# A graph network of four layers: the last three additions of a chunk's sums by node, before or behind the multiplication of the next chunk's messages

## The diff under test

In layers 1 to 3 the additions of groups 4 to 6 of chunk c-1, with their wait for the third part of its sums, stand behind the multiplication of the messages of chunk c in VectorE's order. Nothing else is changed, and the waits of the other engines are as they were.

```diff
                 dve.wait_ge(fac_exp, gpast(l, c))
                 ts(factor[0:1, 2 * H:3 * H], factor[0:1, 2 * H:3 * H], 1.0, None, ALU.subtract).then_inc(fac_less, 1)
-                if prev:
-                    dve.wait_ge(summed[2], past(l, c - 1))
-                    add_sums(l, c - 1, win, 4, GR)
                 dve.wait_ge(wgt_turned, gpast(l, c))
                 tt(msg[:, b, :, 0:MW].rearrange("p k (h f) -> p k h f", h=H),
                    G[:, b, :, 0:MW].rearrange("p k (h f) -> p k h f", h=H),
                    ps_wgt.rearrange("p (h k) -> p k h", h=H).unsqueeze(3).to_broadcast([P, K, H, FW]),
                    ALU.mult).then_inc(messages, 1)
+                if prev:
+                    dve.wait_ge(summed[2], past(l, c - 1))
+                    add_sums(l, c - 1, win, 4, GR)
```

## The computation

```python
e = leaky_relu(a_s[src] + a_d[dst], 0.2)          # one score per edge and head
m = segment_max(e, dst); p = exp(e - m[dst])
z = segment_sum(p, dst)
out = segment_sum(h[src] * (p / z[dst])[:, :, None], dst)
x = layernorm(x + f(out))                          # f: bias, skip or batch norm, by layer
```

## The kernel as it stood

| | before |
|---|---|
| time, median of 3 runs | 8652.97 us (8648.08 to 8656.19) |
| time of the profiled execution | 8654.92 us |
| its span | 8653.2 us |
| PE busy | 6047.6 us (70%) |
| DVE busy | 5776.1 us (67%) |
| ACT busy | 1459.0 us (17%) |
| POOL busy | 6252.1 us (72%) |
| mean granted clock of TensorE | 0.805 |

### Its profile

One profiled execution on the slowest core, in us unless ns is written; L12 is line 12 of the kernel. 1 busy time (PEld: TensorE's weight loads), 2 busy tenths in 40 slices (PEclk: granted clock), 3 DMA queues, 4 the chain that ended last, 5 costly groups with the idle time before them and its releaser, 6 DMA issues.

```text
span 8653.2 us, 132043 instructions
## 1 busy us (share of the span) xinstructions
PE 6047.6 (70%) x36775; PEld 5416.6 (63%) x36776; DVE 5776.1 (67%) x14006; ACT 1459.0 (17%) x5767; POOL 6252.1 (72%) x6595
## 2 busy tenths in 40 slices
PE   6777777777667666766677677676666676667765
PEld 6777777776566666656566666666655665666664
DVE  4433333335777777777777777777777777777777
ACT  2222222223211111111121111111111111111112
POOL 5777777775677777777567777777756777777774
PEclk8888888888788888888767777877877878787776
DMA  4222222222344434434344444444433444444342
GB/s 120 80 79 79 81 78 79 81 79 68 120 120 124 120 121 121 124 121 120 92 121 121 121 120 124 120 121 121 123 99 118 120 122 123 121 120 124 120 121 75
DMA packets 479314, 943.46 MB, mean 109 GB/s; under 512 B 195734, under 2 KB 311717, under 8 KB 479005
## 3 DMA queue, kind: packets, MB, share of 16 engines
q0 software_dynamic: 206336, 462.61, 21.6%
q1 hardware_dynamic: 272630, 478.62, 15.5%
q10 hardware_dynamic: 296, 1.65, 0.1%
HBM read 914.96 MB, written 27.41 MB: 109 GB/s over the span
## 4 chain that ended last, share of the span: by engine, by line
POOL 52%; issue 26%; DMA 7%; DVE 7%; PE 6%; ACTq 1%; DVEq 1%; ACT 1%; SPq 0%; POOLq 0%
POOL G L586 50%; DMA G<-rows,idx 5%; PE ps L777 2%; DMA idx<-in_src 1%; ACTq L969 1%; DVE msg L1376 1%; DVEq L1249 1%; PE ps L750 1%; DVE acc L1275 1%; PE ps L753 1%; ACT shared L941 1%; PE ps L789 1%; DVE acc L1638 1%; POOL rstd L626 0%; DVE shared L1367 0%
## 5 line engine op out<-in xcount | busy, mean ns | idle before, releaser
L586 POOL DMA_INDIRECT G<-rows,idx x6448 | 6111.7, 948 | 2044.0 <-issue 1925.7
L731 PE MATMUL ps<-msg,memb 128*128 128x136 f32 (+2 forms) x12896 | 2429.0, 368 | 774.2 <-DVE msg L1376 774.2
L731 PEld LDWEIGHTS ps<-msg,memb 128*128 128x128 f32 x12896 | 2344.6, 272 | 810.5 <-issue 408.1
L1275 DVE TENSOR_TENSOR acc<-acc,ps 128x136 f32 (+2 forms) x3472 | 1013.6, 292 | 587.7 <-DVE acc L1275 339.0
L1193 DVE TENSOR_TENSOR memb<-rel,ps 128x768 f32<-128x768 f32 x1488 | 1007.3, 724 | 182.5 <-PE ps L731 182.1
L750 PE MATMUL ps<-shared,membT 128*128 x3224 | 743.0, 317 | 493.7 <-DVE msg L1288 447.4
L777 PE MATMUL ps<-shared 128*104 128x128 f32 x4836 | 771.6, 310 | 308.8 <-ACT shared L941 306.3
L750 PEld LDWEIGHTS ps<-shared,membT 128*128 128x128 f32 x3224 | 577.6, 224 | 540.1 <-issue 540.1
L777 PEld LDWEIGHTS ps<-shared 128*104 128x104 f32 x4836 | 643.0, 192 | 393.4 <-ACT shared L941 347.0
L777 PE MATMUL ps<-membT,shared 128*104 128x128 f32 x4836 | 687.3, 289 | 232.4 <-ACT shared L941 209.7
L1288 DVE TENSOR_TENSOR msg<-G,ps 128x512 f32<-128x512 f32 x496 | 280.2, 585 | 771.7 <-PE ps L753 432.7
(11 more groups left out here) (190 smaller groups left out, 5552.0 us busy)
## 6 DMA issues: line engine op xcount, KB each, us to landing
membT<-rel_all SPq DMA_DIRECT2D x186, 832.0 KB
shared<-rel_all SPq DMA_DIRECT2D x186, 832.0 KB
G<-rows,idx POOLq DMA_INDIRECT x6448
shared<-marks_all SPq DMA_DIRECT2D x372, 156.0 KB
shared<-in_edge_attr SPq DMA_DIRECT2D x124, 256.0 KB
shared<-in_edge_attr SPq DMA_DIRECT2D x124, 160.0 KB
rows<-msg SPq DMA_DIRECT2D x36, 288.0 KB, 2.7
idx<-in_src SPq DMA_DIRECT2D x496, 6.5 KB
```

The source lines that it names most:

```text
L586: nc.gpsimd.indirect_dma_start(G[:, b, t, 0:rows[l].shape[1]], None, rows[l], bass.IndirectOffsetOnAxis(idx[:, b, t:t + 1], 0)).then_inc(g ...
L731: last = mm(ps_sum[k // 2][:, 0:width], memb[:, b, k * P:(k + 1) * P], msg[:, b, k, 0:width], start=k % 2 == 0, stop=k % 2 == 1 or k == K - 1)
L1275: tt(a, a, ps_sum[g][:, 0:width], ALU.add).then_inc(added[g], 1)
```

## Expected

The prediction took POOL's serial row gathers to bound layers 1 to 3. Only the uncovered sums at each layer's end were added, 3 times 1.0 us: 8653 + 3 = 8656, say 8655 us, range 8644 to 8670.

## Timing with the edit

Slower: a run takes 2.1% more time than it did.

| | before | changed |
|---|---|---|
| time, median | 8653.42 us (8648.08 to 8658.21, 8 runs) | 8831.11 us (8828.93 to 8834.92, 8 runs) |
| ratio | | 1.0206, 95% interval 1.0194 to 1.0217 |
| span of the profiled execution | 8653.2 us | 8828.8 us |
| mean granted clock of TensorE | 0.805 | 0.772 |

The kernel became 178 us slower, 0.48 us for each of the 372 chunks of layers 1 to 3. The forecast was 8655 us, no change beyond 0.2%.

A forecast was written before the change was run, and what follows sets the result against it.

The forecast's parts named there:

- The kernel is bound by POOL, so an earlier message product gives almost nothing: Layers 1 to 3: POOL issues gathers serially; its 17 waits for the message product in 1000 us sum to 5.2 us.
- The change removes no work, and what it costs is the time of the three additions: VectorE, layers 1 to 3: no work is saved; the three additions take about 1.3 us together, 0.44 us apart.
- The product can start at most 0.37 us earlier, and PE's sums of the same chunk start 1.0 us later: Product's weights were ready at 5021.36, its start was 5021.73; PE's sums (L731) would start near 5024.75, not 5023.77.
- The later scans are swallowed by the wait for PE, and the next product is on time: VectorE's next scans start up to 1.0 us later, absorbed by its 2.2 us a chunk wait for PE at L1331.
- POOL has 1.0 us of slack, and keeps it: Layer 2: product ends at 5023.72, POOL's next chunk begins at 5024.74; this 1.0 us was expected to remain.
- The way to the other side: Later sums push the product past POOL's slack, 0.3 us for 186 chunks, about 8709 us; chance of slower 0.07.

## Looking back

### Why the prediction was wrong

The main cause, shown: moving the three additions brought a register load of 1.6 us into the open on VectorE. Together with the wait for the weights that the additions used to fill, it made VectorE's round longer than the 16.25 us that POOL's 13 gathers take (0.95 us each and 0.30 us between them). With the load hidden again behind a product of 1.88 us, the additions left where the change put them, the kernel took 8672.92 us and not 8831.11. With the load in the open and the additions in their old place it took 8672.34 us. With neither it took 8655.48 us. Either part alone costs 17 us. Both together cost 176 to 178 us. About as much shows in longer gathers: POOL was busy for 6265.8 and 6272.9 us with one part, and for 6252.1 us before. What made them longer was not isolated.

In the changed kernel POOL has to wait for VectorE: its first gather of a chunk starts 0.78 or 0.79 us after the message product that frees its buffer in 119 of 122 chunks of layer 1, in 65 of layer 2 and in 86 of layer 3. In the kernel before it did so in one chunk of the three layers.

The step that failed is that the next message product would be on time, since VectorE's delay of at most 1.0 us would be swallowed by its wait for PE. The sum had no term for the load on VectorE's queue, 1.6 us a chunk. With it the delay would have come to 2.6 us, against 2.2 us of wait that could swallow it.

Point by point:

- **The kernel is bound by POOL, so an earlier message product gives almost nothing.** Right for the kernel before: its gathers stood 0.3 us apart, one chunk in 16.28 us. But this says nothing of how near the next engine is to the same limit.
- **The change removes no work, and what it costs is the time of the three additions.** This is the term that was left out. No instruction was added or removed (132043 in both), but the cost of one was uncovered. The register load (1.03 or 1.63 us on VectorE's queue) had run under the message product, which lasts 2.0 us. Behind the additions, the last of which lasts 0.3 us and waits for the one before, the load starts at 5011.81 and VectorE has nothing to do from 5011.98 until 5013.49. The prediction costed only instructions that the engine itself executes. The timeline of the engine doesn't list the load. In the kernel before, the chain of waits has nothing but gathers around the chunk that the prediction read, and over the whole span it gives the load's line 1%.
- **The product can start at most 0.37 us earlier, and PE's sums of the same chunk start 1.0 us later.** The mechanism was right. In the changed kernel the sums start 1.15 us after the end of the product (5010.88 to 5012.03); before, 0.05 us after it (5023.72 to 5023.77). That hold of PE is not the cause of the loss: with the load hidden again the sums start just as late (1.22 us after the product, as a median, in both kernels), and the kernel took 8672.92 us. Taking the hold away made things worse: with PE's waits taken apart by PSUM bank, so that the sums start 0.06 us after the product, the kernel took 8951.23 us.
- **The later scans are swallowed by the wait for PE, and the next product is on time.** This step failed. The wait was there, and the additions alone asked for 0.75 us a chunk, less than the 1.0 us that was allowed for them. But the load asked for more than they did. The wait was also sized by its total, 2.2 us a chunk in the stretch that was read and 2.1 over the three layers. Of it, 0.42 us can't be given: that is what is left at the run scan (L1331) in the changed kernel (157.5 us in 371 waits). The table below shows what VectorE had and what was asked of it.
- **POOL has 1.0 us of slack, and keeps it.** The slack was read at the wrong gather. It was taken from the end of the product (5023.72) to the gather at 5024.74. That one is the last of its chunk: from the first gather of layer 2 on, 481 = 37 x 13 have started by 5009.70, and 494 = 38 x 13 by 5025.90. The next chunk begins with the gather at 5025.98, 2.26 us after the product. Where POOL truly waits, the gather starts 0.78 us after the product has ended, in each of the 82 chunks of layer 1 between 2600 and 4000 us of the changed kernel (0.78 or 0.79 us). The slack in the chunk that was read was therefore 2.26 less 0.78, 1.5 us. As a median over layer 2 it was 2.8 us. This term was too small, and POOL did not keep it: a round of VectorE that is too long takes from the slack in every chunk until nothing is left.
- **The way to the other side** was named: the product passes POOL's slack. It was priced at 56 us, with the later sums as the reason and in half of the chunks. POOL did come to wait for the product, but because of the load beside the additions, and in nearly every chunk of layer 1.

The count of gathers (L586) in the kernel before, from the first one of layer 2 on, in brackets, and the first gather of the next chunk:

```profile
4407.00:5009.70 602.70, 455.99 (x481) 0.77 0.41 122
4407.00:5025.90 618.90, 468.26 (x494) 0.78 0.41 122
```

```profile
5025.98 0.94 POOL L586 DMA_INDIRECT G<-rows,idx  x1 [0.30 <-issue]
```

Idle time of VectorE by the instruction that it stands ahead of, us in all (372 chunks), from the waits of the whole span. What differs is the place of the additions and that of the load:

| | first scan, L1319 | run scan, L1331 | message product | next chunk's first instruction, L1300 ("issue") | time |
|---|---|---|---|---|---|
| kernel before | 99.6 | 794.6 | 2.5 | 1.6 | 8655.48 |
| additions moved, load hidden | 44.8 | 549.6 | 243.0 | 40.0 | 8672.92 |
| additions in place, load in the open | 2.5 | 297.1 | 2.6 | 625.8 | 8672.34 |
| changed kernel: both | 2.6 | 157.5 | 276.1 | 582.3 | 8831.11 |

What VectorE could give in the kernel before is what the first two columns lost until the changed kernel: 99.6 less 2.6, plus 794.6 less 157.5, is 734 us, or 1.97 us a chunk. The two parts ask for 276.1 less 2.5, plus 582.3 less 1.6, which is 854 us, or 2.30 us a chunk. The load alone asks for 1.68 us and the additions alone for 0.75 us, both below 1.97. Only together do they overdraw, by 0.32 us a chunk on average. The measured loss is 0.48 us. The sum goes by averages over three layers, and what makes up the difference was not isolated.

The loss is largest in layer 1, where a chunk went from 16.28 to 17.06 us, against 16.50 and 16.65 us in layers 2 and 3. VectorE has more work there: in the stretches from which these times come it is busy for 12.8 us a chunk in layer 1, and for 12.1 and 12.2 us in the other two. That is most of the difference between the layers. PE's clock may add to it in some chunks. The timeline of the changed kernel in layer 1:

```profile
3026.72 0.52 PE L789 MATMUL ps<-ident,shared 104*1 104x104 f32 x4 [2.29 <-DVE shared L1322]
...
3032.59 2.00 DVE L1373 TENSOR_TENSOR msg<-G,ps 128x1768 f32<-128x1768 f32 x1 [1.17 <-PE ps L807]
...
3035.37 0.94 POOL L586 DMA_INDIRECT G<-rows,idx  x1 [1.45 <-DVE msg L1373]
```

PE waits 2.29 us for VectorE's scan. VectorE then waits 1.17 us for the turned weights, against 0.67 us in the chunk before it. POOL stands still for 1.45 us and starts 0.78 us after the product has ended at 3034.59. The granted clock between 2600 and 4000 us is 0.77, and was 0.82 before; in the kernels with one part alone it is 0.80 and 0.81. How much of the loss is the clock's was not isolated.

The load holds back what stands behind it in VectorE's order, and not what was issued ahead of it. Before, the product of 5021.73 ran on over the load at 5022.1. In the changed kernel the load runs from 5011.81 to 5013.45, and the product behind it starts at 5013.49, though VectorE is idle from 5011.98. The load is what it waits for: with the order of the two lines turned, the idle of this kind ahead of it is 0.2 us at the longest. The Trainium skill, Advanced Engine Details and Errata, section Sequencer Loop, says that a control instruction is executed in microcode, and that other engine instructions can be read and queued while it is. Whether the product behind the load was queued in that time the trace doesn't tell; what it shows is that it did not start.

### What to carry to other kernels

Before moving short instructions on an engine, look at what its queue does behind them. A register load or other queue work is free only under a long instruction already issued, so keep a long one directly ahead of each such load; here the order of two lines was worth 158 us. And when one engine sets the pace, find by how much the next is below it, before spending an idle time that looks like slack. Count in the time from the semaphore to the start (0.78 us here), and where many instructions share one line, count them to find the one that truly waits.

### What the runs showed of the hardware

- A load of the window numbers (seven for a chunk) into VectorE's registers took 1.03 or 1.63 us on its queue, and the engine's next instruction waited for it. ScalarE shows the same kind of gap: its own load from `jtab` ran from 5013.27 to 5014.82 in the changed kernel, with 1.47 us of idle ahead of the copies that follow it.
- A wait taken away from PE made the kernel 120 us slower. With its sums done sooner, PE stood idle for 3.00 us in the chunk shown, the granted clock went from 1.00 to 0.50, and one short step behind the idle time took 0.85 us. That step took over 0.7 us in 232 of 372 chunks, against 107 in the changed kernel; most others took 0.49 us. The Trainium skill, TensorE: Matmul & The Clock Gate, Part 1, names the two states, 1.2 GHz when idle and 2.4 GHz when busy. This trace shows both levels, as granted clocks of 0.50 and 1.00. The low one came behind the idle time: the clock was 1.00 in 2.90 us in which PE did nothing, and 0.50 in a stretch soon after it, in which PE was busy for 3.77 of 3.90 us.
- On POOL, the first gather behind a wait started 0.78 or 0.79 us after the end of the VectorE instruction that it waited for, in all 82 chunks of a stretch in which POOL truly waited.
